# Moving the key-projection broadcast between the two projection halves, and changing slots and lag in the attention stage

**Profile.** One profiled execution on the slowest core, in us unless ns is written; L12 is line 12 of the kernel. 1 busy time (PEld: TensorE's weight loads), 2 busy tenths in 40 slices (PEclk: granted clock), 3 DMA queues, 4 the chain that ended last, 5 costly groups with the idle time before them and its releaser, 6 DMA issues.

```text
span 2556.6 us, 22891 instructions; the slowest of 8 cores (2542.0 to 2556.7 us)
## 1 busy us (share of the span) xinstructions
PE 1535.7 (60%) x6784; PEld 673.4 (26%) x6784; DVE 921.7 (36%) x1978; ACT 757.4 (30%) x1406; POOL 215.9 (8%) x381
## 2 busy tenths in 40 slices
PE   1222268885794244555555555555555199959998
PEld 0111123332340011222222222222222044423443
DVE  3544412221232177666555554454442000000000
ACT  3444401111111144555555554445442000000000
POOL 1111100001210000000000000000000200020000
PEclk9999999998895555677777677666765599989999
DMA  8666542222621311210200010000000954254630
GB/s 216 198 189 193 156 94 56 54 56 57 115 68 42 111 38 42 79 28 27 67 25 21 17 58 13 21 17 13 13 5 9 184 203 146 101 107 116 214 132 33
DMA packets 172859, 212.82 MB, mean 83 GB/s; under 512 B 108482, under 2 KB 139202, under 8 KB 168514
## 3 DMA queue, kind: packets, MB, share of 16 engines
q1 hardware_dynamic: 132386, 133.75, 18.0%
q0 software_dynamic: 40352, 77.62, 12.0%
HBM read 175.68 MB, written 56.62 MB: 91 GB/s over the span
## 4 chain that ended last, share of the span: by engine, by line
PE 50%; DVE 17%; issue 12%; DMA 9%; ACT 9%; SPq 2%; POOL 1%; DVEq 1%; ACTq 0%; POOLq 0%
PE ps_s L317 38%; PE ps_ov L317 8%; PE ps_pt L317 4%; DMA AR<-WF 4%; SPq L304 2%; DVE ps_s L706 2%; ACT AR L788 2%; DVE AR L719 2%; DVE AR L791 2%; ACT AR L711 2%; DVE AR L754 2%; DVE sb_small L469 1%; ACT AR L442 1%; DVE AR L758 1%; DMA AR<-q_dram 1%
## 5 line engine op out<-in xcount | busy, mean ns | idle before, releaser
L317 PE MATMUL ps_s<-AR 128*128 128x512 bf16 x3328 | 749.4, 385 | 143.9 <-DMA AR<-ao 61.1
L317 PE MATMUL ps_pt<-sb_id,AR 128*128 128x128 bf16 x1600 | 229.4, 285 | 441.1 <-DVE AR L482 162.8
L317 PEld LDWEIGHTS ps_s<-AR 128*128 128x128 bf16 x3328 | 322.8, 99 | 543.1 <-issue 182.0
L317 PE MATMUL ps_ov<-AR,vtok 128*128 128x512 bf16 x640 | 251.9, 520 | 280.0 <-ACT AR L788 214.7
L317 PEld LDWEIGHTS ps_pt<-sb_id,AR 128*128 128x128 bf16 x1600 | 160.5, 128 | 587.4 <-issue 568.9
L317 PE MATMUL ps_s<-kT,AR 128*128 128x512 bf16 x640 | 266.3, 573 | 32.5 <-DMA AR<-q_dram 29.1
L711 ACT ACTIVATE AR<-ps_s,sb_negb 128x512 bf16<-128x512 f32 x320 | 219.9, 687 | 212.3 <-PE ps_s L317 113.2
L929 DVE TENSOR_TENSOR AR<-ps_s,AR 128x512 f32<-128x512 f32 x64 | 44.3, 692 | 531.2 <-PE ps_s L317 531.2
L728 ACT ACTIVATE AR<-AR,sb_negb 128x512 bf16<-128x512 bf16 (+3 forms) x128 | 174.2, 1361 | 28.0 <-DVE AR L722 13.5
L706 DVE TENSOR_TENSOR ps_s<-ps_s,sb_maskS 128x512 f32<-128x512 f32 x128 | 89.4, 699 | 220.6 <-PE ps_s L317 178.3
L317 PEld LDWEIGHTS ps_ov<-AR,vtok 128*128 128x128 bf16 x640 | 64.5, 116 | 387.6 <-issue 371.0
(11 more groups left out here) (78 smaller groups left out, 1023.5 us busy)
## 6 DMA issues: line engine op xcount, KB each, us to landing
AR<-xnt SPq DMA_DIRECT2D x59, 512.0 KB, 7.6
AR<-X SPq DMA_DIRECT2D x16, 1024.0 KB, 9.7
AR<-WF SPq DMA_DIRECT2D x16, 1024.0 KB, 7.1
AR<-kpb_dram SPq DMA_DIRECT2D x32, 512.0 KB, 3.4
AR<-X SPq DMA_DIRECT2D x32, 512.0 KB, 7.1
OUT<-AR POOLq DMA_DIRECT2D x32, 512.0 KB, 5.0
AR<-ao SPq DMA_DIRECT2D x27, 512.0 KB, 3.3
qfT_dram<-vtok POOLq DMA_DIRECT2D x16, 512.0 KB, 4.1
```

Source lines behind the costliest of these rows:

```text
L317: e.matmul(o, l, r, start=st, stop=sp),
```

**Old kernel.**

- median of 3 runs: 2563.49 us (2561.5 to 2568.02)
- profiled execution: 2558.36 us, span 2556.6 us
- PE (TensorE matmul) busy: 1535.7 us, 60%
- PEld (weight load): 673.4 us, 26%
- DVE (VectorE): 921.7 us, 36%
- ACT (ScalarE): 757.4 us, 30%
- POOL (GpSimd): 215.9 us, 8%
- second stage (330 to 770 us): granted TensorE clock 0.91 and 0.96
- `kp` section (770 to 868 us): PE busy 36.76 us, granted clock 0.50
- attention (868 to 1985 us): granted clock 0.57 to 0.70

**Reference program.**

```python
xn = _layernorm(x, axis=-1)
x = x + _L0_attn_ref(xn, Wq, Wk, Wv, Wo, head_scales) + _L0_ffn_ref(xn, weight, bias)

# attention: T = C = 2048, H = 8 heads, KVH = 2, DH = 256
q = rope(xn @ Wq); k = rope(xn @ Wk); v = xn @ Wv      # k, v repeated for 4 heads each
scores = where(causal, einsum('bhtd,bhsd->bhts', q, k) / 16, NEG)
out = softmax(scores) @ v
qp = einsum('bhtd,hd->bht', q[..., :3], dirs)
kp = einsum('bhsd,hd->bhs', k[..., :3], dirs)
geo = where(causal, qp[..., :, None] * kp[..., None, :], NEG)
out = out + scales * (softmax(geo) @ v - out)
attention = out @ Wo
# ffn: xn @ ternary(weight).T + bias
```

**Modification.** The `kp` section becomes a function that is called at the start of the second half, ahead of the loads of WQ for heads 4 to 7. Its staging tiles move to a free part of `vtok`, its row matmul also carries the tag of the v transposes (they share `ps_pt1`), and one of the two barriers around it is gone. In attention the number of slots over which the units are split goes from 9 to 11, and the distance between a transpose and its output unit from 4 to 6.

```diff
+P3_SLOTS = 11
+P3_LAG = 6
...
+        def emit_kpb():
+            kpb_sts = [vtok[:, 3072:5120], vtok[:, 5120:7168]]
+            for h in range(H):
+                kpb_st = kpb_sts[h % 2]
+                kpb_st_t = f"kpb_st{h % 2}"
+                kvc = 2 * (h // 4)
+                for tt5 in range(4):
+                    mm(ps_pt1[0:1, 0:512], sb_dirs[:, h:h + 1],
+                       kT[:, kvc * T + tt5 * 512:kvc * T + (tt5 + 1) * 512],
+                       True, True, ["sb_dirs", "kT"], ["pskp", "p2vt"])
+                    vop(lambda e, o=sb_kprow[0:1, tt5 * 512:(tt5 + 1) * 512],
+                        x=ps_pt1[0:1, 0:512]: e.tensor_copy(o, x),
+                        ["pskp"], ["kprow"])
+                for tt5 in range(4):
+                    mm(ps_ov0[:], sb_ones[:], sb_kprow[0:1, tt5 * 512:(tt5 + 1) * 512],
+                       True, True, ["sb_ones", "kprow"], ["pskpb"])
+                    sop(lambda e, o=kpb_st[:, tt5 * 512:(tt5 + 1) * 512], x=ps_ov0[:]:
+                            e.copy(o, x), ["pskpb"], [kpb_st_t])
+                dma(ap["kpb_dram"][h], kpb_st, [kpb_st_t], ["kpb_dram"], q="gpd", stream=kpb_st_t)
...
         for hpp in range(2):
             if hpp == 1:
+                emit_kpb()
                 cast_quarter(2)
                 cast_quarter(3)
...
-        rec.barrier()
-        kpb_sts = [a16(0, 2048), a16(2048, 2048)]
-        for h in range(H):
...
         rec.barrier()
...
-            LAG = 4
+            LAG = P3_LAG
...
-                np_slots = 9
+                np_slots = P3_SLOTS
                 nchunk = (len(pending) + np_slots - 1) // np_slots if pending else 0
```

**Predicted.** Where the change acts first, one dependency chain of small matmuls, copies and a store was taken to set the time. The barrier's 3.3 us plus the lag's 4, about 7 of 2563.5, gave 2556 us, range 2532 to 2578.

**Outcome.** The kernel now needs 3.7% less time.

| | before | after |
|---|---|---|
| median | 2567.69 us (2557.88 to 2629.01) | 2478.98 us (2460.33 to 2611.48) |
| ratio, 95% interval | | 0.9632 [0.9589, 0.9675] |
| profiled execution | 2558.36 us | 2466.09 us |

The kernel is 3.7% faster, about 94 us (0.0368 x 2567.69). Some executions of every kernel here are a few per cent longer at a lower clock on one die; they are in the ranges and medians, not in the ratios.

What follows compares the result with a forecast made beforehand.

Steps and rivals of the forecast that it cites:

- The step that failed: Attention: an output unit waits for the eviction just emitted whatever the lag, so the longer lag was allowed 4 us.
- Its other reason: Attention: the double-buffered transposes take over much of the stall that the longer lag removes; no size of its own.
- The upper bound: Attention: removing 48 waits of TensorE for ScalarE's evictions, 2.8 us each, would give at most 136 us.
- The rival with the wrong sign: Attention: second output units wait behind VectorE's softmax work, half a microsecond on some 50 slots, 25 us; 2585 us, slower 0.22.
- The move: Between projection halves: the moved chain overlaps nothing and still costs 92.0 us; one barrier goes, 3.3 us, perhaps 5.
- The slots: Attention: eleven slots change the split for the first of four key groups alone, units per slot 2 to 1.

**Why the prediction was wrong.**

The kernel came out 3.7% faster (ratio 0.9632 [0.9589, 0.9675]), about 94 us, where about 7 were forecast and the low end of the range was 32 us below the time before. The direction was right, but for reasons that account for a small part of the gain; the size was not.

**Main cause.** The lag is the number of key chunks between a chunk's transposition and the output matmuls that use it. Transposed probabilities are evicted from PSUM by ScalarE for even key chunks and by VectorE for odd ones, and since all evictions carried one tag (the name by which one engine's instruction is made to wait for another's), each output matmul waited for the newest eviction ahead of it. With a lag of 4, right behind the first softmax part of a query tile (`softmax_A`), that was a ScalarE cast queued behind five exponentials: in the last group TensorE's output matmuls stood idle for ScalarE for 130.2 us of 408.8. A lag of 6 shifts the order of units against the slots, so that a VectorE cast is the newest one there, with 1.8 us of work ahead of it in place of 5.7; the wait for ScalarE fell to 20.1 us and that for VectorE rose from 21.2 to 52.7. A head took 54.6 us before and about 47 after. With the lag of 6 alone attention was 71.6 us shorter of the 83.8 that the whole change gave (mean of the eight cores), and the kernel took 0.9732 [0.9649, 0.9815] of its time.

Three runs tell this from a plain effect of distance. With the lag left at 4 and only the eviction engines swapped, the last group fell by 46 us (408.8 to 363.0). With lag 6 and the engines swapped too, the long waits were back and the group rose to 389.4. With lag 4 and a tag of its own for each chunk, so that no output matmul waits for a newer eviction than its own, the group took 290.2 us and the kernel 0.9134 [0.9119, 0.9149] of its time.

**The step that failed.** The prediction held that an output unit waits for the eviction just emitted whatever the lag. That was right. From it, it concluded that the lag is worth almost nothing, 4 us. It didn't ask on which engine the newest eviction would then run and what was queued ahead of it there. That term measured 72 us of attention and 7 more in the last head's units behind it, 79 together. Its other reason, that the transposes' own waits take over much of the stall, was partly right: in the last group they took over 29 us (13.6 to 42.6) of the 79 that the output matmuls' waits lost. The upper bound that it worked out first from the waits for ScalarE, 48 waits of 2.8 us or 136 us, was a little nearer to what was measured than the 4 us it settled on.

**The rival with the wrong sign.** The prediction named the shift to the other engine as the way to a slower kernel: an output unit behind VectorE's softmax work, half a microsecond more per slot. The shift is the one that happened, but it was priced without the wait that it replaces: 1.46 us for VectorE stands where 4.47 us for ScalarE stood. The VectorE evictions' waits of 135.9 us for transposes that were quoted as evidence were a sign of a starved VectorE, not of a late one: they are time in which VectorE had nothing ahead of the cast.

**The move.** The prediction held that the moved chain of small matmuls overlaps with nothing, and that one barrier less gives 3.3 us. The first was right: on core 2 the chain takes about 90 us in its new place as well (628.35 to 718.79 us, 92.0 before), and TensorE then still waits 22.85 us for the WQ loads (24.46 before). The second fits what was seen at its place: on the mean of the eight cores attention began 5.0 us earlier after the change and 5.5 us with the move alone. But the kernel's time didn't show it: with the move alone the ratio was 1.0005 [0.9982, 1.0028], because attention then took 9.8 us more.

**The slots.** Right that 11 slots change the split in the first group alone: 17.5 us per head became 15.6. With the slots alone the ratio was 0.9966 [0.9937, 0.9996], about 9 us. The prediction gave this no term of its own.

**Open.** The engine effect was isolated in the last group, and seen the other way round in the first, where swapping the engines at lag 4 brought 20.6 us of new waits for ScalarE and cost 24.1 us. The second and third groups gain 10.5 and 9.6 us with the change (mean of the cores), most of it with the lag alone (8.1 and 9.3), but the swap at lag 4 moved them by +7.0 and -15.7 us; which slots do that wasn't taken apart. Also open is why attention took longer with the move alone, and with it some 13 us of the whole change that the three parts measured singly don't give.

**What to carry to other kernels.**

When a change alters the interleaving of two streams, write down for each slot which instruction the next one really waits for, on which in-order engine it runs, and what stands ahead of it there; a wait that moves to another engine has to be priced net of the wait that it replaces. Where a distance between producer and consumer seems not to help, look at the tag: one tag for a whole buffer turns "my chunk is ready" into "the newest chunk is ready". Here a tag for each chunk at the old distance gave 0.9134 [0.9119, 0.9149] of the time, more than twice the gain of tuning the lag around the shared one. "Perfetto Trace Analysis" of the Trainium skill, section "Optimization Strategy", advises to find for each gap the semaphore and the instruction that updates it; in this kernel that led to the ScalarE cast, and the step to take besides is to ask whether the waiting instruction needs that one at all.

**What the runs showed of the hardware.**

TensorE's granted clock rose where many waits were removed: in the last group it was 0.69 before, 0.70 after the change, and 0.81 with a tag for each chunk. There 920 recorded matmuls took 169.85 us busy in place of 221.15 for 904, and TensorE's idle time fell by 70 us while the group fell by 121. So the removed waits went with a gain larger than their own length. How much of it is due to the clock wasn't isolated by a run.
